# Sums on GpSimd before the softmax denominators, with earlier setup loads, a lighter stage end and split expert weights

## The edit

It has four parts. Setup: the loads have semaphores of their own and another order, the identity is made first, and the first batch's rows are turned and split inside setup. Self-attention: POOL adds the shifted tiles 1, 2 and 3 of each pair onto one sum after its selection; the denominators of a group are then products of the first 128 columns of tile 0 and of that sum of 384 columns; PE and ACT take the values ahead of the denominators. Boundary: SyncE no longer waits for its stores at the end of self-attention, but in the cross stage, ahead of the loads of v. Experts: rows and first weights are split by DVE into high and low fp32r parts, and the first layer is three fp32r products in place of one fp32 product. The diff, cut:

```diff
@@ -128,12 +131,12 @@
 
         @block.sync
         def _(sp):
-            sp.dma_start(wq[:], I["wq"]).then_inc(loaded_self, 16)
-            sp.dma_start(wku[:], I["wk_up"]).then_inc(loaded_self, 16)
-            sp.dma_start(wvu[:], I["wv_up"]).then_inc(loaded_self, 16)
-            sp.dma_start(wo[:], I["wo"].rearrange("(h p) n -> p h n", p=P)).then_inc(loaded_self, 16)
-            sp.dma_start(wkd[:], I["wk_down"]).then_inc(loaded_self, 16)
-            sp.dma_start(C["wvd"][:], I["wv_down"]).then_inc(loaded_self, 16)
+            sp.dma_start(wq[:], I["wq"]).then_inc(wq_in, 16)
+            sp.dma_start(wku[:], I["wk_up"]).then_inc(up_in, 16)
+            sp.dma_start(wvu[:], I["wv_up"]).then_inc(up_in, 16)
+            sp.dma_start(wkd[:], I["wk_down"]).then_inc(down_in, 16)
+            sp.dma_start(C["wvd"][:], I["wv_down"]).then_inc(down_in, 16)
+            sp.dma_start(wo[:], I["wo"].rearrange("(h p) n -> p h n", p=P)).then_inc(wo_in, 16)
             sp.dma_start(cq[:], I["Wq"]).then_inc(loaded, 16)
             sp.dma_start(ckv[:], I["Wkv"]).then_inc(loaded, 16)
             sp.dma_start(C["xall"][:], I["x"].rearrange("b (n p) d -> p (b n) d", p=P)).then_inc(loaded, 16)
...
@@ -178,18 +182,21 @@
 
         @block.tensor
         def _(pe):
-            pe.wait_ge(consts, 11)
-            pe.wait_ge(loaded_self, 16 * 6)
+            pe.wait_ge(consts, 2)
+            pe.wait_ge(wq_in, 16)
             for h in range(HS):
                 t = pe.transpose(pq[h // 4][:, h % 4, :], wq[:, h * D:(h + 1) * D], C["ident"][:])
                 if h % 4 == 3:
                     t.then_inc(turned, 1)
+            pe.wait_ge(up_in, 32)
             pe.transpose(pu[:, 0, :], wku[:], C["ident"][0:DL, 0:DL])
             pe.transpose(pu[:, 1, :], wvu[:], C["ident"][0:DL, 0:DL]).then_inc(turned, 1)
+            first.turn(pe, C["xs"], C["ident"])
             pe.wait_ge(copied, 3)
             for h in range(HS):
                 t = pe.matmul(pa[:, h, :], wqT[:, h, :], upT[:, 0, :], start=True, stop=True)
             t.then_inc(combined, 1)
+            pe.wait_ge(wo_in, 16)
             for h in range(HS):
                 t = pe.matmul(pv[DL * (h % REP):DL * (h % REP) + DL, h // REP, :], upT[:, 1, :], wo[:, h, :],
                               start=True, stop=True)
...
                 dve.tensor_copy(wqT[:, 4 * k:4 * k + 4, :], pq[k][:]).then_inc(copied, 1)
             dve.wait_ge(turned, 3)
             dve.tensor_copy(upT[:], pu[:]).then_inc(copied, 1)
+            first.low(dve)
+            dve.wait_ge(down_in, 32)
+            for c in range(4):
+                dve.wait_ge(down_high, 1 + c)
+                dve.tensor_tensor(C["wk_lo"][:, :, c * DL:(c + 1) * DL], wkd[:].rearrange("p (g l) -> p g l", l=DL),
+                                  f(C["wk_hi"][:, :, c * DL:(c + 1) * DL]), ALU.subtract).then_inc(low, 1)
...
@@ -218,13 +226,14 @@
         def _(act):
             for k, name in enumerate(("ln_l_g", "ln_l_b", "ln_m_g", "ln_m_b")):
                 act.dma_start(C["gb"][:, k:k + 1], I[name].rearrange("(p a) -> p a", a=1)).then_inc(loaded, 16)
+            act.wait_ge(down_in, 32)
+            for c in range(4):
+                act.activation(C["wk_hi"][:, :, c * DL:(c + 1) * DL],
+                               wkd[:].rearrange("p (g l) -> p g l", l=DL), ACT.Copy).then_inc(down_high, 1)
+            first.high(act)
             act.wait_ge(combined, 1)
             for c in range(2):
                 act.activation(twice(C["aq_hi"], c), pa[:], ACT.Copy).then_inc(high, 1)
-            act.wait_ge(loaded_self, 16 * 6)
-            for c in range(4):
-                act.activation(C["wk_hi"][:, :, c * DL:(c + 1) * DL],
-                               wkd[:].rearrange("p (g l) -> p g l", l=DL), ACT.Copy).then_inc(high, 1)
 
 
 class Count:
...
+    def turn(self, pe, xs, ident, b=0):
+        pe.wait_ge(self.x_in, 16 * b + 16)
+        for t in range(NT):
+            last = pe.transpose(self.ps[:, t * P:(t + 1) * P], xs[:, t, :], ident[:])
+        self.turned.done(last)
+
+    def high(self, act, b=0):
+        self.turned.now(act, b, 1)
+        self.high_done.done(act.activation(self.hi[:], self.ps, ACT.Copy))
+
+    def low(self, dve, b=0):
+        self.high_done.now(dve, b, 1)
+        self.low_done.done(dve.tensor_tensor(self.lo[:], self.ps, f(self.hi[:]), ALU.subtract))
+        self.kept.done(dve.tensor_copy(self.xT[:], self.ps))
...
-        den = m.sb("den", [P, T])
+        psums = m.sb("psums", [P, REP, SELF_N[1]])
         oraw = m.sb("oraw", [P, T])
         rden = m.sb("rden", [P, T])
         oT = m.sb("oT", [P, KVS, T])
         y = m.sb("y", [P, NT, D])
-        x1 = m.sb("x1", [P, NT, D])
-        lat = m.sb("lat", [P, NT, D])
+        x1, vout = C["x1"], C["vout"]
+        lat, den = x1, C["cross"].nmax[:].rearrange("p n d -> p (n d)")
...
@@ -516,6 +549,24 @@
                         last = pool.affine_select(out=tiles, in_=tiles, compare_op=ALU.is_ge, fill=0.0, base=0,
                                                   pattern=[[0, 2], [1, P]], channel_multiplier=-1)
                     selected.done(last)
+                    for i in unit:
+                        if i:
+                            add(p, j, i)
+
+            def add(p, j, i):
+
+                r = p % PB
+                heads = slice(2 * (r % 2), 2 * (r % 2) + 2)
+                tile = lambda k, first: probs[:, 2 * r:2 * r + 2, SELF_AT[k] + first:SELF_AT[k] + SELF_N[k]]
+                part = psums[:, heads, SELF_N[1] - SELF_N[i]:]
+                selected.now(pool, p, j + 1)
+                if i == 1:
+                    if p >= 2:
+                        den_done.now(pool, p // 2 - 1, 1)
+                    summed.done(pool.tensor_tensor(part, tile(0, P), tile(1, 0), ALU.add))
+                else:
+                    summed.now(pool, p, i - 1)
+                    summed.done(pool.tensor_tensor(part, part, tile(i, 0), ALU.add))
 
             def copy_keys(g):
 
@@ -544,6 +595,7 @@
                     pool.wait_ge(stored, 16 * SETUP_STORES)
                     for s in range(2):
                         load_pair_weights(pool, C, s, s, C["w_first"])
+            rden_done.now(pool, B * KVS - 1, 1)
             pool.memset(X.nmax[:], 0.0).then_inc(X.zeroed, 1)
             pool.memset(f(X.ones_r[:]), 1.0).then_inc(X.zeroed, 1)
 
...
@@ -581,14 +633,9 @@
                     sp.dma_start(C["vals"][b].rearrange("(s x) p k c -> x s p k c", x=2)[x, :, x * DH:x * DH + TAIL, FULL, :]
                                  .rearrange("s p c -> p s c"),
                                  vout[TAIL * b:TAIL * (b + 1), n % VOUTS, :].rearrange("p (s x c) -> p x s c", x=2, c=P)[:, x, :, :]
-                                 ).then_inc(v_kept[n % VOUTS], 16)
+                                 ).then_inc(tail_kept[min(b, 1)], 16)
             x1_done.now(sp, B - 1, NT)
             sp.dma_start(C["x1all"][:, B - 1, :, :], x1[:]).then_inc(x1_kept.sem, 16)
-
-            sp.wait_ge(stored, 16 * SETUP_STORES)
-            x1_kept.now(sp, B - 1, 16)
-            for k in range(VOUTS):
-                sp.wait_ge(v_kept[k], 16 * (len(range(k, B * FULL, VOUTS)) + (2 * B if k == n % VOUTS else 0)))
 
         @block.tensor
         def _(pe):
...
@@ -722,11 +765,18 @@
                 return last
 
             def denominators(g):
+                summed.now(pe, 2 * g + 1, NT - 1)
+                for r in range(REP):
+                    out = den_ps[DL * r:DL * r + DL, :]
+                    pe.matmul(out[:, 0:P], C["ones"][:, 0:DL], probs[:, REP * (g % KVS) + r, 0:P], start=True, stop=True)
+                for r in range(REP):
+                    out = den_ps[DL * r:DL * r + DL, :]
+                    last = pe.matmul(out[:, P:T], C["ones"][:, 0:DL], psums[:, r, :], start=True, stop=True)
+                den_done.done(last)
+
+            def values(g):
                 exp_done.now(pe, 2 * g + 1, SU)
                 selected.now(pe, 2 * g + 1, SU)
-                den_done.done(weigh(g, den_ps, lambda j: C["ones"][:, 0:DL]))
-
-            def values(g):
                 v_kept_low.now(pe, g // KVS, 1)
                 at = g % KVS * DL
                 o_done.done(weigh(g, o_ps, lambda j: vlat[:, j, at:at + DL]))
...
@@ -803,10 +853,10 @@
                     max_row(p + 1)
                     if b + 1 < B:
                         turn_x(b + 1)
-                    denominators(p // 2)
+                    values(p // 2)
                     if b:
                         turn_inputs(b - 1)
-                    values(p // 2)
+                    denominators(p // 2)
                 elif r == 2:
...
                         X.keys(pe, C, 0, 0)
+                    values(p // 2)
                     denominators(p // 2)
-                    values(p // 2)
                     if b:
                         project_values(b - 1, range(V_AT[0], V_AT[1]), p)
 
```

(114 more changed lines are left out.)

34 lines of the change are left out of this document (7 added, 27 removed).

## The computation

```python
# self-attention
scores = einsum('bqhrd,bkhd->bhrqk', q, k) * scale      # causal mask
probs  = softmax(scores, axis=-1)
y      = einsum('bhrqk,bkhd->bqhrd', probs, v).reshape(B, T, 1024) @ wo
x = layernorm(x + y)
# cross-attention: kv_input = concat(ln(ctx), ln(x)); 16 heads of 64
x = layernorm(x + cross(ctx, x))
# experts: each takes up to 640 routed rows
h       = gelu(einsum('ecd,edf->ecf', exp_batches, c_fc))
exp_out = einsum('ecf,efd->ecd', h, c_proj)
x = layernorm(x + combine(exp_out))
```

## Where the time went without the edit

| | |
|---|---|
| time, median of 3 runs | 960.45 us (960.02 to 961.88) |
| profiled execution, its own time | 960.5 us |
| span of that execution | 958.7 us |
| granted PE clock, mean of the span | 0.942 |
| PE busy | 828.1 us (86%) |
| DVE busy | 641.0 us (67%) |
| ACT busy | 459.0 us (48%) |
| POOL busy | 521.2 us (54%) |

### Its profile

How to read it: one execution, slowest core, us unless ns; L and a number is a source line. 1 busy time by engine, 2 the same in 40 slices (tenths; PEclk the granted TensorE clock), 3 DMA queues, 4 the chain that set the end, 5 groups by cost and what they waited for, 6 DMA issues and landing times. The chain is left out here.

```text
span 958.7 us, 16610 instructions
## 1 busy us (share of the span) xinstructions
PE 828.1 (86%) x5488; PEld 505.9 (53%) x5488; DVE 641.0 (67%) x1061; ACT 459.0 (48%) x638; POOL 521.2 (54%) x363
## 2 busy tenths in 40 slices
PE   3777898986699999999999999999999988159980
PEld 3545565654456555655565555555555435147860
DVE  1656878676468788878887888788878547412325
ACT  1453656563456555555555565556565513113321
POOL 4121222120087868686868787778777814725452
PEclk9978999998899999999999999999999999569995
DMA  6990122222701110111011001101110010114324
GB/s 207 250 207 17 44 87 75 57 71 77 210 7 56 55 37 18 55 55 32 23 55 55 21 33 55 55 20 35 55 55 9 25 44 26 53 45 131 99 68 131
DMA packets 78394, 64.89 MB, mean 68 GB/s; under 512 B 5138, under 2 KB 66506, under 8 KB 78232
## 3 DMA queue, kind: packets, MB, share of 16 engines
q1 hardware_dynamic: 72632, 57.28, 21.4%
q0 software_dynamic: 3040, 6.11, 2.0%
q10 hardware_dynamic: 2688, 1.05, 0.4%
HBM read 35.59 MB, written 28.33 MB: 67 GB/s over the span
## 5 line engine op out<-in xcount | busy, mean ns | idle before, releaser
L1224 POOL TENSOR_TENSOR psum<-psum,probsx 128x1024 f32<-128x1024 f32 (+1 forms) x128 | 313.5, 2449 | 11.1
L402 DVE TENSOR_REDUCE halves<-mx 128x2 f32<-128x668 f32 x256 | 212.5, 851 | 72.3 <-PE mx L368 69.0
L1354 ACT ACTIVATE probsx<-sc 128x1024 f32<-128x1024 f32 x192 | 196.1, 1025 | 64.7 <-PE sc L1279 55.4
L1299 PE MATMUL sc<-probsx,v 128*64 128x512 f32 x640 | 154.8, 605 | 2.1 <-ACT probsx L1354 1.1
L1224 POOL TENSOR_TENSOR psum<-probsx 128x1024 f32<-128x1024 f32 x32 | 76.7, 2397 | 111.0 <-ACT probsx L1354 111.0
L1392 DVE RECIPROCAL rdenx<-denx 128x512 f32<-128x512 f32 x32 | 107.3, 3353 | 28.5 <-ACT denx L1364 28.5
L516 POOL TENSOR_SCALAR_AFFINE_SELECT probs<-probs 128x256 f32<-128x256 f32 x64 | 25.5, 410 | 138.6 <-ACT probs L895 138.6
L368 PE MATMUL mx<-ks,qs 64*128 64x334 f32 x512 | 84.1, 342 | 7.4 <-ACTq L238 7.4
L1299 PEld LDWEIGHTS sc<-probsx,v 128*64 128x64 f32 x640 | 39.3, 136 | 95.0 <-issue 69.6
L1273 PE MATMUL sc<-qs,ks 64*128 64x512 f32 x384 | 86.2, 441 | 0.4 <-ACT probsx L1354 0.4
L1277 PE MATMUL sc<-qs,ks 64*128 64x512 f32 x384 | 77.0, 392 | 0.0
(11 more groups left out here) (238 smaller groups left out, 1449.4 us busy)
## 6 DMA issues: line engine op xcount, KB each, us to landing
v<-vals SPq DMA_DIRECT2D x32, 384.0 KB, 3.6
vals<-vout SPq DMA_DIRECT2D x20, 512.0 KB, 3.3
w<-wpair SPq DMA_DIRECT2D x30, 256.0 KB, 3.9
xslots<-empty SPq DMA_DIRECT2D x16, 325.0 KB, 10.3
xe<-xslots SPq DMA_DIRECT2D x8, 325.0 KB, 3.3
yrows<-zero SPq DMA_DIRECT2D x4, 512.0 KB, 5.7
vals<-zero SPq DMA_DIRECT2D x4, 512.0 KB, 6.7
wf<-in_L_ffn_c_fc SPq DMA_DIRECT2D x8, 256.0 KB, 3.7
```

Of the source, the lines that this page charges most:

```text
L402: self.maxed.done(dve.tensor_reduce(self.halves[:, k, t, :], self.mx[k][:, :, 0:HALF], AX_X, ALU.max, negate=True))
L1224: summed.done(pool.tensor_tensor(psum[s][rows, :, :], probs[rows, :, 0, :] if c == 1 else psum[s][rows, :, :], probs[rows, :, c, :], ALU.add))
L1299: last = pe.matmul(o_ps[head[h], :], v[s][:, c, head[h]], probs[:, h, c, :], start=(c == 0), stop=(c == FULL - 1))
L1354: expd.done(act.activation(probs[rows, :, c, :], sc[c % 2][rows, :, :], ACT.Exp, scale=CROSS_SCALE))
```

## Expected

It took setup as bound by the last of six loads, self-attention by PE and DVE together. 960.5 - 7 (setup) - 5 (self-attention) - 4 (boundary) + 3 (experts) gave about 947 us, between 937 and 956 in eight cases of ten.

## On the chip

Run time went up by 1.3%.

The changed kernel takes 973.41 us (971.15 to 978.09, 4 runs), the kernel before 960.86 us beside it. The ratio is 1.0131, with a 95% interval of 1.0095 to 1.0167: slower by 12.5 us, where some 13 us faster had been forecast.

What follows compares the result with a forecast made beforehand.

Steps and rivals of the forecast that it cites:

- four terms: Whole kernel: setup 7 us gained, self-attention 5 us gained, boundary 4 us gained, experts 3 us slower.
- I take the experts as 3 us slower in all: Experts: DVE's two copies of 0.69 us grow to about 3.3 us, of which PE can hide 1.9 us.
- The gain on the other side of that term: Experts, first layer: three one-pass products take 0.45 us where one took 0.61, saving about 1.2 us an expert.
- Self-attention: Self-attention stage: shorter denominator products relieve PE of 12 us over eight groups, 5 us of them counted as gain.
- cost PE little: Self-attention: POOL's sums, 3.7 us a pair, end behind the values and so hardly delay PE.
- strongest way to a slower kernel: Self-attention, experts: sums delay selection, PE waits 1.5 us in eight groups; eight experts lose 1.5 us each; 963 us; slower 0.04.
- Setup: Start to first key product: waiting on the first load alone brings that product from 22.99 to about 16 us, 7 us gained.
- The boundary: End of self-attention: some 9 us pass in stores and barrier; dropping the wait for landing gains 4 us.

## Review

### Why the prediction was wrong

The forecast was 947 us, the kernel took 973.4. Of four terms one held, one missed its sign, one came out at a third, and one was too small by a factor of almost six.

**The main cause is the expert stage**, which the prediction took as 3 us slower in all and which became 17.4 us slower (82.7 to 100.2 us; 98.2 and 98.4 in two other traces with the same experts). With the expert stage alone put back to one fp32 product and no splitting, the kernel took 957.7 us, 15.7 us less than changed. The step that failed is "I take the experts as 3 us slower in all". It looked at DVE's work between two PE events, and had that nearly right: with the first weights loaded an expert earlier, so that only the work was left, PE waited 0.92 us for a scaled tile where the prediction's figures give 1.4 (3.3 us of DVE work less 1.9 us of two tiles). It left out when that work can begin. The splitting waits for weights, the weights are loaded only when the expert two before has written its last tile, rows are issued first, and one semaphore stands for both weights. The unchanged loads had slack, because PE needed them only after the layer in progress; the change made DVE need them ahead of that layer's scaling. DVE stood idle 5.3 us for each of six experts, 32.0 us in all, and the weights' transfer of 3.9 us entered the ring that runs from a freed weight buffer to the next. Loading the first weights an expert earlier, ahead of the rows and on a semaphore of their own, brought the stage to 89.9 us and the kernel to 963.3 us.

The gain on the other side of that term was too big as well. Three fp32r products in place of a fp32 one were to save 1.2 us an expert. A product of 320 columns now follows the last every 0.15 us, as forecast, but from the first product of the layer to the turning of rows it took 3.86 us with early weights, 4.38 us before: 0.5 us saved. Most of the difference is the 0.61 us for a fp32 product. It was read from 39.3 us busy, which held stretches at a lower clock: the first expert's 8 products took 7.25 us at a granted clock of 0.64. Where the clock was 1.00, 8 products took 4.38 us, 0.55 each. Short pauses took the rest. PE's waits for ACT, whose gelu takes 0.70 us for each quarter of the layer, grew from 2.2 to 3.1 us over the stage. The two copies that were put at 0.69 us each are not alike: the second has 128 columns and takes 0.28 us.

**Self-attention** was to gain 5 us and lost 4.3 (223.6 to 227.9 us; 229.0 and 230.7 in two other traces with the additions). The sentence that failed is that POOL's sums "cost PE little" because they end behind the values. They did end in time, and PE had 10.4 us less to do in the stage, but it stood idle 53.4 us in place of 38.7. With the sums left out and the long products back the kernel took 967.0 us, 6.4 us less than changed, and PE's idle time was 39.0 us. With short products and no additions, two of four tiles left out of the denominators, it took 961.5 us, and the idle time was 45.2 us. So the additions cost PE 8.2 us of waiting, in two ways. No run has the one without the other; their shares are read from PE's waits.

The larger share, 4.4 us, is the way that the prediction had named as its strongest way to a slower kernel and then left out of its sum: the additions hold back the selection. POOL does the last selection of a pair behind an addition of 768 columns (1.8 us), and PE's product with the values six times began 0.1 us after that selection's end. It waited 5.4 us in all there, 0.9 us without the additions; the prediction had feared 1.5 us in each of eight groups.

The other share, 3.8 us, came over DVE. A multiplication of 128 x 512 took 2.31 us beside an addition and 0.69 alone; the multiplications in the square roots of the norm took 0.38 us in the mean, up to 1.14, and 0.17 alone. PE then waited for the norm's rows 11.7 us in place of 9.0, and ahead of the products for the maxima 26.7 in place of 25.5. The engines' busy times (POOL 5 of 25 us) had shown room for the additions; that the room was shared with DVE they could not show. By the Trainium skill, GPSIMD Engine Reference, Specifications, GpSimd's SBUF interfaces are shared with VectorE, with contention for DVE instructions in a two-port mode or with two SBUF inputs. The trace agrees for two SBUF inputs: the multiplications stretched. Scalings of one SBUF tile stretched too (342 to 453 ns in the mean); whether they ran in a two-port mode no run here shows. Reciprocals of an SBUF tile kept their 3.35 us, and maxima that read PSUM their 820 ns.

The shorter products did not bring their 5 us for certain either. The denominators of a group cost PE 1.26 us less, where 1.5 had been reckoned. Without the additions the stage was 1.1 us shorter than with long products by the traces, and the kernel 5.5 us faster by the medians.

**Setup** was to gain 7 us and gained 8.2: the first key product came at 14.83 us and not at 22.99 (14.6 to 15.7 in the traces of the other kernels with this setup). The wait for the last of six loads had been the bound, as the idle time of 10.41 us ahead of PE's first product said.

**The boundary** was to gain 4 us; between the last maxima and the first product of the next stage it gained 1.9 (11.4 to 9.5 us), and up to the experts 1.3. No run changed setup or boundary alone; both terms are read from the traces. The step that was mis-sized is the wait for landing: SyncE's pause behind its last store's issue was 2.6 us before and is 0.8 us now, so only 1.8 us were there to be had. The prediction had counted some 9 us from the last value copy to the next stage; the rest of them is the issue of nine stores, 3.9 us, and the barrier, which stayed.

### What to carry to other kernels

When an operation is put on an engine ahead of work that another engine waits for, follow its inputs back: a load with slack for its old reader may have none for the new one. Cost the ring, from buffer freed to buffer freed, not the work between two events. And idle time on GpSimd is not free: ask what stands behind the added work in GpSimd's own queue and who waits for that, and what DVE does in SBUF while it runs; here 7.7 us of additions for a group of two pairs saved PE 1.3 us and cost the kernel more.

### What the runs showed of the hardware

A DVE operation with two SBUF inputs that meets a POOL addition is not slowed in proportion but held: started 0.04 us after an addition of 1.80 us, a multiplication of 0.69 us ended 0.55 us after the addition. In self-attention 13 DVE operations, with two SBUF inputs or scaling an SBUF tile, of 10, 128 or 512 columns, started inside an addition. All 13 ended behind it, those of 10 and 128 columns within 0.1 us of its end, and they took 9.4 us more than they take alone. The length is thus set by what is left of POOL's operation, so that small operations suffer most for their size: one of 0.17 us alone took 1.14 us. Three reciprocals that started inside additions took 3.35 us, as alone.

A wait of PE can cost more than itself, but need not. Behind its wait of 2.22 us in one expert, the granted clock of the next 5 us was 0.66, and 24 products took 4.56 us, where they took 2.94 us at full clock after a wait of 0.92 us. That expert was 13.1 us from the next, the others 11.5 to 12.0. Behind a wait of 2.18 us the clock was 0.66 as well; behind waits of 2.23 and 2.69 us it stayed at 1.00.
